# A graph layer and a routed expert layer on one core: a ring of 64 gathered tiles, uneven chunks, and 48 tiles gathered ahead

## The chip, the core and the metric

The kernel runs on one core of a Trainium2 chip. The metric is the device time of one execution in microseconds (us). Engines are named as in the profile: PE (TensorE, matrix products), DVE (VectorE), ACT (ScalarE), POOL (GpSimd), SP (SyncE, which here only issues transfers). Each works through its own list of instructions in order; they meet only at semaphores.

## What is computed

A graph layer, then a feed-forward layer with eight experts of which each node takes two, both with a residual:

```python
# N = 6250 nodes, D = 256, E = 106250 edges sorted by dst, self-loops included
def _L0_gnn_ref(x, edge_index, edge_weight, node_lock, W, b):
    W_eff = W with entries below a threshold per input column set to 0
    h = x @ W_eff.T
    lock = locked[dst] | (src == dst)
    msg = edge_weight[:, None] * h[src]
    norm_feat_msg = jnp.linalg.norm(msg, axis=1)
    mask0 = (norm_feat_msg < 0.1 * mean(norm_feat_msg)) & ~lock
    msg = jnp.where(mask0[:, None], 0.0, msg)
    return jax.ops.segment_sum(msg, dst, num_segments=n) + b

def _L0_ffn_ref(x, gamma, beta, Wr, br, W1, b1, W2, b2):
    xn = layernorm(x) * gamma + beta
    logits = xn @ Wr + br                       # 8 experts
    top_vals, top_idx = jax.lax.top_k(logits, 2)
    w = softmax(top_vals)
    return sum over the two experts e of w_e * (gelu(xn @ W1[e] + b1[e]) @ W2[e] + b2[e])   # H = 512

x = x + _L0_gnn_ref(_layernorm(x), ...)
x = x + _L0_ffn_ref(_layernorm(x), ...)
```

(Shortened; the lines that are not code say what the code does.)

## The kernel before

**Units.** Edges lie in 831 tiles of 128 (`TILES`). Nodes lie in 49 windows of 128. Since edges are sorted by target, a window's edges are some 17 neighbouring tiles. A *column* is one pair of tile and window: for it ACT makes a weight row (`keep`, L1064), DVE turns that into a 128x128 matrix S that holds the edge weight where an edge's target is a node of the window (`hots`, L1356), and PE multiplies S with the tile's gathered rows of h and adds into the window's sum in PSUM (`add_up`, L1165). Windows go in seven *chunks* of 7; each has 132 columns (18 per window and 6 spare), 924 in all. The table of tile and window per column is made on the chip by POOL.

**First part** (up to about 287 us): edge records, the histogram of target and source for the threshold (DVE L499 to L506, PE L596), layer norm, h = x W, whose rows are stored by seven transfers of SP (L712). POOL makes the column table and adds the bias (L471) and then has nothing to do. A block of the program ends when all engines have come to its end.

**Second part.** A general round (`gen_...`), which in this case is done once and adds nothing, comes first. Then one loop counts g through the columns and beyond them; on each engine it places the work of that g in the engine's list. POOL's list is made by lots of 8 tiles: `gather_lot` fetches a tile's 128 rows of h by an indirect DMA (L1005) into a ring `G` of 40 tiles, and waits once per lot until PE has used up what stood in those 8 places. DVE prepares a lot's coefficients (`lot`) before the first column that may need it, and waits there for all eight gathers of the lot.

**Experts.** When a chunk's sums are complete, DVE adds them to the chunk's rows (`evict`, L1364); while it does so PE can't begin the next chunk. Rows are normed, routed and counted at fixed columns behind the chunk's end (`TOP_AT`, `COUNT_AT`, `PLACE_AT`); then POOL writes each row twice into slots sorted by expert (`scatter`, L1017, two DMAs per window, after a wait for DVE's `pos_slot`). From 54 columns behind the chunk's end (`MOE_AT`) one expert tile of 128 slots is begun every 5 columns (`PACE`): SP loads its rows and its W1, PE turns the rows (L1205), makes the hidden layer (L1216) and the output (L1229), SP stores it. A chunk has 2*7+8 = 22 tiles, 154 in all. Then POOL fetches each row's two results (`gather_outputs`, L1030, part 0 and part 1), and DVE adds them with their weights (`combine`, L1479). All of POOL's DMAs stand in one list:

```python
for q in range(LOTS):
    gather_lot(q)
    for c in range(CHUNKS - 1):
        if q == (STARTS[c + 1] * EACH + 56) // LOT:
            scatter(c)
    for c in range(CHUNKS - 2):
        for part in range(2):
            if q == (STARTS[c + 2] * EACH + 72 + 22 * part) // LOT:
                gather_outputs(c, part)
```

The lines of the profile are those of the kernel before; its functions follow.

## Time and profile before

| | us |
|---|---|
| median of 3 runs | 1966.49 (1958.7 to 1967.09) |
| the profiled execution, its own time | 1961.82 |
| its span, first to last instruction | 1959.6 |
| PE busy | 1394.5 (71%) |
| POOL busy | 1092.2 (56%) |
| DVE busy | 931.6 (48%) |
| ACT busy | 730.1 (37%) |

The page's busy time counts an instruction itself. On POOL there are 0.30 us between a DMA instruction and the next (shown as idle, released by "issue") even when nothing is waited for, so its busy share understates how full it is. "PEclk" is the clock granted to TensorE as a share of 2.4 GHz. A row of the timeline shows start, duration, engine, line, operation, and in brackets the idle time of the engine before it and what ended it.

### The profile page before, as it was taken

To read this page: it belongs to the slowest core of one execution; us is meant where nothing else is said; L and a number is where in the kernel's file an instruction comes from. 1 tells how busy PE (TensorE), PEld (TensorE's weight loads), DVE (VectorE), ACT (ScalarE), POOL (GpSimd) and SP (SyncE) were. 2 spreads that over 40 slices of the span, in tenths; PEclk is the share of its full clock that TensorE was granted. 3 is DMA by queue.
4 is the path that set the end of the run, shared out by engine and by line. 5 is a ranking of instruction groups with operands and counts; after the bars stand their busy time and mean duration, and the time that the engine had idled before them with its cause. 6 is when DMAs were issued, how large, how long until landed. Compare 5 with 4: busy or idle time off the path is not lost. (4 is left out here: it accounts for less than half of the span.)

```text
span 1959.6 us, 30368 instructions
## 1 busy us (share of the span) xinstructions
PE 1394.5 (71%) x7510; PEld 1188.1 (61%) x7517; DVE 931.6 (48%) x2874; ACT 730.1 (37%) x1984; POOL 1092.2 (56%) x1163
## 2 busy tenths in 40 slices
PE   2647972665639985778868877688857885889494
PEld 2546861444428874667747766577746774778483
DVE  7988872443334534445434444344434444444132
ACT  0643410333324543435433443344433452444121
POOL 2871004777567646766476746775577747730412
PEclk7778975777579988889969988789989997989697
DMA  5001116933437754667546664667456754654474
GB/s 165 1 1 38 56 50 239 357 105 106 131 126 215 220 171 132 200 180 220 150 163 211 208 187 139 202 208 227 143 175 216 229 157 148 211 161 140 164 251 133
DMA packets 195707, 320.14 MB, mean 163 GB/s; under 512 B 25552, under 2 KB 122049, under 8 KB 195426
## 3 DMA queue, kind: packets, MB, share of 16 engines
q1 hardware_dynamic: 146162, 183.03, 28.5%
q0 software_dynamic: 49392, 135.37, 23.3%
q8 instruction: 60, 0.98, 0.2%
q14 instruction: 93, 0.76, 0.1%
HBM read 253.25 MB, written 65.05 MB: 162 GB/s over the span
## 5 line engine op out<-in xcount | busy, mean ns | idle before, releaser
L1005 POOL DMA_INDIRECT big<-h_rows,scratch x831 | 795.8, 958 | 386.7 <-issue 239.5
L1165 PE MATMUL ps<-big 128*128 x1848 | 579.4, 441 | 362.6 <-DVE big L1356 362.4
L1165 PEld LDWEIGHTS ps<-big 128*128 128x128 f32 x1848 | 372.0, 220 | 463.9 <-issue 417.7
L1064 ACT ACTIVATE big<-scratch,coef 128x128 f32 x924 | 391.2, 488 | 659.3 <-DVE coef L1343 457.5
L1356 DVE SCALAR_TENSOR_TENSOR big<-nodes,coef,big 128x128 f32<-128x128 f32 x924 | 305.1, 349 | 488.6 <-ACT big L1064 403.1
L1216 PEld LDWEIGHTS ps<-xTt,big 128*128 128x128 f32 x2464 | 319.6, 204 | 12.2 <-issue 3.8
L1216 PE MATMUL ps<-xTt,big 128*128 128x128 f32 x2464 | 320.7, 287 | 2.9 <-ACT hidT L1101 2.9
L1229 PE MATMUL ps<-acc,hidT 128*128 x1232 | 303.3, 390 | 16.1 <-issue 8.1
L1229 PEld LDWEIGHTS ps<-acc,hidT 128*128 128x128 f32 x1232 | 237.5, 196 | 53.5 <-issue 20.7
L1101 ACT ACTIVATE hidT<-ps,param_cols 128x128 f32<-128x128 f32 x616 | 175.2, 366 | 211.2 <-PE ps L1216 207.4
L1017 POOL DMA_INDIRECT slot_inputs<-scratch,pos_slot x98 | 96.4, 984 | 148.6 <-DVE pos_slot L1433 120.9
L1030 POOL DMA_INDIRECT acc<-slot_outputs,pos_got x98 | 98.5, 1005 | 132.6 <-DMA slot_outputs<-yrow 59.9
L596 PE MATMUL ps<-partA,big 128*128 128x147 bf16 x832 | 121.1, 315 | 35.7 <-DVE partA L506 35.6
L1336 DVE COPY coef<-scratch 128x8 f32<-128x8 f32 x104 | 19.7, 189 | 251.7 <-DMA big<-h_rows,scratch 251.6
L596 PEld LDWEIGHTS ps<-partA,big 128*128 128x128 bf16 x832 | 97.6, 120 | 55.7 <-DVE partA L506 40.9
L1456 DVE TENSOR_SCALAR xTt<-ps,param_cols 128x128 f32<-128x128 f32 x308 | 111.4, 403 | 33.1 <-PE ps L1205 32.9
L1467 DVE TENSOR_TENSOR yrow<-ps,acc 128x256 f32<-128x256 f32 x154 | 64.8, 420 | 119.4 <-PE ps L1229 92.8
L1205 PE MATMUL ps<-ident,acc 128*128 128x128 f32 x308 | 64.4, 294 | 35.6 <-DMA acc<-slot_inputs 34.0
L1205 PEld LDWEIGHTS ps<-ident,acc 128*128 128x128 f32 x308 | 45.4, 152 | 55.4 <-DMA acc<-slot_inputs 36.6
L991 POOL COPY gen_idx<-scratch 128x2 int32 x1 | 0.6, 608 | 133.1 <-issue 133.1
L506 DVE TENSOR_TENSOR partA<-oneA,w_parts 128x2352 bf16<-128x2352 bf16 x52 | 72.7, 1398 | 0.0
L626 PE MATMUL ps<-WT,xT 128*128 128x256 f32 x196 | 49.1, 391 | 26.6 <-DVEq L559 26.6
(253 smaller groups left out, 1000.1 us busy)
## 6 DMA issues: line engine op xcount, KB each, us to landing
big<-in_L_ffn_W_dram SPq DMA_DIRECT2D x154, 512.0 KB, 4.1
acc<-slot_inputs SPq DMA_DIRECT2D x154, 128.0 KB
slot_outputs<-yrow SPq DMA_DIRECT2D x154, 128.0 KB
big<-h_rows,scratch POOLq DMA_INDIRECT x831
scratch<-rows SPq DMA_DIRECT2D x14, 896.0 KB, 7.2
h_rows<-scratch SPq DMA_DIRECT2D x7, 899.5 KB, 4.7
rows<-acc SPq DMA_DIRECT2D x1, 6272.0 KB, 25.3
rows<-scratch SPq DMA_DIRECT2D x7, 896.0 KB, 6.5
```

Of the source, the lines that this page charges most:

```text
L596: last = pe.matmul(ps[:, 5, 0:3 * WINDOWS], oneB[:, s, t // INNER, :, t % INNER], partA[:, s, t // INNER, :, :, t % INNER].rearrange("p a ...
L1005: nc.gpsimd.indirect_dma_start(G[:, t % RING, :], None, h_dram, bass.IndirectOffsetOnAxis(ap=src_rows[:, t, 0:1], axis=0)).then_inc(gather ...
L1017: nc.gpsimd.indirect_dma_start(xs_dram[c % 2], bass.IndirectOffsetOnAxis(ap=pos_slot[:, k, j:j + 1], axis=0), xg[:, j, :], None).then_inc( ...
L1030: nc.gpsimd.indirect_dma_start(y_got[:, j, :], None, ys_dram[c], bass.IndirectOffsetOnAxis(ap=pos_got[:, c, part, j:j + 1], axis=0)).then_ ...
L1064: act.activation(keepw[:, g % KEEP, :], lockc[:, c % 2, bass.ds(win * P, P)], ACT.Identity, scale=coef[:, 1, bass.ds(slot, 1)], bias=coef[ ...
L1101: last = act.activation(hidT[:, n % 2, k, :], ps[:, HID, k * P:(k + 1) * P], ACT.Gelu, bias=b1T[:, bass.ds(expert * HC + k, 1)])
L1165: pe.matmul(psf[:, bass.ds(win * D, D)], S[:, g % HOTS, :], G[:, bass.ds(slot, 1), 0:D].rearrange("p a d -> p (a d)"), start=False, stop=F ...
L1205: last = pe.transpose(ps[:, XT, k * P:(k + 1) * P], xrow[:, n % XS, k * P:(k + 1) * P], ident[:, :])
L1216: last = pe.matmul(ps[:, HID, h * P:(h + 1) * P], w1_now[:, n % XS, k, h * P:(h + 1) * P], xTt[:, n % 2, k, :], start=(k == 0), stop=(k == ...
L1229: last = pe.matmul(ps[:, Y, 0:D], hidT[:, n % 2, k, :], w2_sb[:, bass.ds(expert * (HC * D) + k * D, D)], start=(k == 0), stop=(k == HC - 1))
L1356: dve.scalar_tensor_tensor(S[:, g % HOTS, :], nodes[:, bass.ds(win * P, P)], coef[:, 2, bass.ds(slot, 1)], keepw[:, g % KEEP, :], ALU.is_e ...
L1456: last = dve.tensor_scalar(xTt[:, n % 2, k, :], ps[:, XT, k * P:(k + 1) * P], gamma_col[:, k:k + 1], beta_col[:, k:k + 1], ALU.mult, ALU.add)
```

## The change

It makes the ring 64 tiles long and lets POOL wait per gather instead of per lot. To have room, the buffers beside the ring move or shrink: one buffer of rows `xc` instead of two, `xg` and `xo` in the same place for the first four chunks (so ACT's norm of chunk c now waits for the store of chunk c-2), the column table in two halves loaded chunk by chunk, and for the last three chunks buffers that lie in the ring, which is free by then. The chunks have 5, 8, 8, 8, 8, 7 and 5 windows; the number of columns stays 924. A chunk has 2n+7 tiles (17, 23, 23, 23, 23, 21, 17, together 147), one per 6 columns, from 66 columns behind the chunk's end, and later where the chunk before has not begun its last. POOL gathers the first 48 tiles at the end of the first part, when all of h is stored.

```diff
-RING = 40
+RING = 64
+EARLY = 6
...
-    SIZES = [GROUP] * GROUPS
+    SIZES = [5, 8, 8, 8, 8, 7, 5]
+    MOST = max(SIZES)
...
-    MOE_AT, PACE = 54, 5
+    MOE_AT, PACE = 66, 6
     HID_AT, OUT_AT, LATE = PACE + 1, 2 * PACE + 2, 4
-    MTILES = [2 * n + EXPERTS for n in SIZES]
+    MTILES = [2 * n + EXPERTS - 1 for n in SIZES]
...
-    TURN_AT = [COL0[c + 1] + MOE_AT + PACE * (n - FIRST[c]) for n, c in enumerate(CHUNK_OF)]
-    COMBINE_AT = [COL0[c + 2] + 88 if c + 2 <= CHUNKS else TOTAL + COLS + 88 for c in range(CHUNKS)]
-    END = COMBINE_AT[CHUNKS - 1] + 60
+    TURN_AT = []
+    for n, c in enumerate(CHUNK_OF):
+        soonest = COL0[c + 1] + MOE_AT
+        TURN_AT.append(max(soonest, TURN_AT[-1] + PACE) if n else soonest)
+    DONE_AT = [TURN_AT[FIRST[c + 1] - 1] + OUT_AT + LATE + 2 for c in range(CHUNKS)]
+    SHARED = CHUNKS - 3
+    COMBINE_AT = [[COL0[c + 2] + 97, COL0[c + 2] + 123] for c in range(SHARED)]
+    COMBINE_AT += [[TOTAL + 46, TOTAL + 76], [DONE_AT[CHUNKS - 2] + 12, DONE_AT[CHUNKS - 2] + 32],
+                   [DONE_AT[CHUNKS - 1] + 12, DONE_AT[CHUNKS - 1] + 13]]
...
                         at = acc[:, k * GROUP:(k + 1) * GROUP, :]
                         g.tensor_tensor(at, at, bias_b[:, :].unsqueeze(1).to_broadcast([P, GROUP, D]), ALU.add)
+
+                    pool.wait_ge(h_out, GROUPS * 16)
+                    for t in range(EARLY * LOT):
+                        nc.gpsimd.indirect_dma_start(
+                            G[:, t, :], None, h_dram,
+                            bass.IndirectOffsetOnAxis(ap=src_rows[:, t, 0:1], axis=0)
+                        ).then_inc(gathered[t // LOT], 16)
...
+            xc, xg = row_sized(0), row_sized(1)
...
+            ends = big[:, 0:5 * MOST * D].rearrange("p (a j d) -> p a j d", a=5, j=MOST)
+            xo = [xg] * SHARED + [ends[:, a] for a in range(3)]
+            got_rows = lambda c, part: y_got if c < SHARED else ends[:, 3 + part]
...
-            TOP_AT, COUNT_AT, PLACE_AT, EXP_AT, SOFT_AT = 33, 35, 38, 42, 46
+            TOP_AT, COUNT_AT, PLACE_AT, EXP_AT, SOFT_AT = 30, 32, 35, 38, 42
+            GATHERS_AT = 92
...
-                    pool.wait_ge(gen_done, 1)
-
                     def gather_lot(q):
-                        if q >= RING // LOT:
-                            pool.wait_ge(added_up, columns_on(LOT * (q - RING // LOT) + LOT - 1))
+                        if q == RING // LOT - 1:
+                            pool.wait_ge(gen_done, 1)
                         for t in range(LOT * q, min(LOT * q + LOT, TILES)):
+                            if t >= RING and columns_on(t - RING) > columns_on(t - RING - 1):
+                                pool.wait_ge(added_up, columns_on(t - RING))
                             nc.gpsimd.indirect_dma_start(
...
-                    for q in range(LOTS):
+                    for q in range(EARLY, LOTS):
                         gather_lot(q)
                         for c in range(CHUNKS - 1):
-                            if q == (STARTS[c + 1] * EACH + 56) // LOT:
+                            if q == (STARTS[c + 1] * EACH + 60) // LOT:
                                 scatter(c)
-                        for c in range(CHUNKS - 2):
+                        for c in range(SHARED):
                             for part in range(2):
-                                if q == (STARTS[c + 2] * EACH + 72 + 22 * part) // LOT:
+                                if q == (STARTS[c + 2] * EACH + GATHERS_AT) // LOT + part:
                                     gather_outputs(c, part)
+                    gather_outputs(SHARED, 0)
                     scatter(CHUNKS - 1)
-                    for c in range(CHUNKS - 2, CHUNKS):
+                    gather_outputs(SHARED, 1)
+                    for c in range(SHARED + 1, CHUNKS):
                         for part in range(2):
                             gather_outputs(c, part)
...
+                            if 2 <= c < SHARED + 2:
+                                act.wait_ge(stored, 16 * (c - 1))
-                        act.activation(xg[:, j, :], xc[:, c % 2, j, :], ACT.Identity, scale=sc[:, 0, j:j + 1],
+                        act.activation(xg[:, j, :], xc[:, j, :], ACT.Identity, scale=sc[:, 0, j:j + 1],
```

The column table takes uneven chunks into account, which adds some thirty small operations and seven wider ones to POOL's list in the first part.

How POOL's list of DMAs changes, first where the second part begins (`scratch` holds the source numbers, `big` the ring; before, the list from the end of the first part on):

```order
L471 TENSOR_TENSOR acc<-acc,bias_b 128x1792 x7
L389 UNCONDITIONAL_BRANCH
...
L996 DMA big<-h_rows,gen_idx 128x257 x2
...
L1005 DMA big<-h_rows,scratch 128x257 x176
L1017 DMA slot_inputs<-scratch,pos_slot 3072x256 x14
```

and after the change:

```order
L494 TENSOR_TENSOR acc<-acc,bias_b 128x1792 x7
L498 DMA big<-h_rows,scratch 128x257 x48
L402 UNCONDITIONAL_BRANCH
...
L1046 DMA big<-h_rows,gen_idx 128x257 x2
...
L1055 DMA big<-h_rows,scratch 128x257 x104
L1067 DMA slot_inputs<-scratch,pos_slot 3200x256 x10
```

The branch is the end of the first part: 48 of the gathers now stand ahead of it. The first scatter comes after 152 tiles instead of 176.

Next POOL's list over one chunk in the middle (before, from one scatter to the next):

```order
L1017 DMA slot_inputs<-scratch,pos_slot 3072x256 x14
L1005 DMA big<-h_rows,scratch 128x257 x16
L1030 DMA acc<-slot_outputs,pos_got 128x256 x7
L1005 DMA big<-h_rows,scratch 128x257 x24
L1030 DMA acc<-slot_outputs,pos_got 128x256 x7
L1005 DMA big<-h_rows,scratch 128x257 x80
```

and after the change:

```order
L1067 DMA slot_inputs<-scratch,pos_slot 3200x256 x16
L1055 DMA big<-h_rows,scratch 128x257 x32
L1085 DMA acc<-slot_outputs,pos_got 128x256 x8
L1055 DMA big<-h_rows,scratch 128x257 x8
L1085 DMA acc<-slot_outputs,pos_got 128x256 x8
L1055 DMA big<-h_rows,scratch 128x257 x96
```

The two parts of the result gathers now stand 8 tiles apart, not 24, and further from the scatter.

Last SP's list where the rows of the last chunk's first tile are loaded (the row that waits for `sent`), before:

```order
L951 DMA acc<-slot_inputs 128x256 [waits turned4]
L955 ISA [waits hid_up]
L955 DMA big<-in_L_ffn_W_dram 128x2x512
L960 DMA slot_outputs<-yrow 128x256 [waits y_down] x6
L951 DMA acc<-slot_inputs 128x256 [waits turned4,sent]
```

and after the change:

```order
L997 DMA acc<-slot_inputs 128x256 [waits turned4]
L1001 ISA [waits hid_up]
L1001 DMA scratch<-in_L_ffn_W_dram 128x2x512
L1006 DMA slot_outputs<-yrow 128x256 [waits y_down]
L997 DMA acc<-slot_inputs 128x256 [waits turned4,sent]
```

Before, six results of the chunk before are stored in a row ahead of that load, that is, its last tiles are done before the last chunk's first is loaded. Now loads of both chunks follow each other with one result between them. Of the 147 tiles 34 now stand behind the last column, 17 of each of the last two chunks; before it were 28 of 154, 6 and 22.

## Rows read from the trace of the kernel before

**Rows 1.** The profile's page: its span, and busy us, share and instructions by engine

```profile
span 1959.6 us, 30368 instructions
PE 1394.5 (71%) x7510; PEld 1188.1 (61%) x7517; DVE 931.6 (48%) x2874; ACT 730.1 (37%) x1984; POOL 1092.2 (56%) x1163
```

**Rows 2.** Instructions by line: busy us, mean ns | idle us before, and its releasers

```profile
L1005 POOL DMA_INDIRECT big<-h_rows,scratch x831 | 795.8, 958 | 386.7 <-issue 239.5 <-PE ps L1165 125.8 <-DVEq L1302 17.5
L1017 POOL DMA_INDIRECT slot_inputs<-scratch,pos_slot x98 | 96.4, 984 | 148.6 <-DVE pos_slot L1433 120.9 <-issue 27.7
L1030 POOL DMA_INDIRECT acc<-slot_outputs,pos_got x98 | 98.5, 1005 | 132.6 <-DMA slot_outputs<-yrow 59.9 <-DVE scratch L1479 47.8 <-issue 25.0
```

**Rows 3.** Timeline of DVE: start us, us taken; the emptying of the sums (L1364)

```profile
1128.70 2.02 DVE L1364 TENSOR_TENSOR scratch<-scratch,ps 128x1792 f32<-128x1792 f32 x1 [3.42 <-PE ps L1165]
1346.59 2.02 DVE L1364 TENSOR_TENSOR scratch<-scratch,ps 128x1792 f32<-128x1792 f32 x1 [3.43 <-PE ps L1165]
1772.81 2.02 DVE L1364 TENSOR_TENSOR scratch<-scratch,ps 128x1792 f32<-128x1792 f32 x1 [3.43 <-PE ps L1165]
```

**Rows 4.** By stretch: us, each engine's busy us, PEclk, DMA share, GB/s

```profile
1129.00:1347.00 218.00, 166.84 (x900) 143.83 (x900) 95.58 (x356) 88.85 (x241) 142.43 (x148) 0.87 0.60 189
```

**Rows 5.** Timeline of POOL inside that chunk: the instructions that had to wait

```profile
1138.74 0.95 POOL L1005 DMA_INDIRECT big<-h_rows,scratch  x1 [8.36 <-PE ps L1165]
1153.20 0.94 POOL L1005 DMA_INDIRECT big<-h_rows,scratch  x1 [4.53 <-PE ps L1165]
1168.76 0.94 POOL L1005 DMA_INDIRECT big<-h_rows,scratch  x1 [5.87 <-PE ps L1165]
1182.44 1.09 POOL L1005 DMA_INDIRECT big<-h_rows,scratch  x1 [3.99 <-PE ps L1205]
1198.85 1.00 POOL L1017 DMA_INDIRECT slot_inputs<-scratch,pos_slot  x1 [6.56 <-DVE pos_slot L1433]
1278.85 0.94 POOL L1030 DMA_INDIRECT acc<-slot_outputs,pos_got  x1 [3.32 <-DVE scratch L1479]
```

**Rows 6.** By stretch, columns as in Rows 4: 36 columns after a chunk's end

```profile
1128.70:1187.60 58.90, 48.60 (x274) 42.25 (x274) 27.31 (x100) 29.17 (x78) 28.23 (x31) 0.91 0.61 185
```

**Rows 7.** End of the first part: last h stores, their landing, last DVE step, first gather

```profile
246.55 14.83 SPq L712 DMA_DIRECT2D h_rows<-scratch  x2
h_rows<-scratch SPq DMA_DIRECT2D x7, 899.5 KB, 4.7
286.62 0.16 DVE L574 TENSOR_SCALAR thr<-ps 128x1 f32<-128x1 f32 x1 [0.73 <-PE ps L638]
310.94 0.94 POOL L1005 DMA_INDIRECT big<-h_rows,scratch  x1 [17.50 <-DVEq L1302]
```

**Rows 8.** Timeline of POOL in the first part: one operation, twice

```profile
65.29 2.91 POOL L429 TENSOR_SCALAR scratch<-scratch,first 7x132 f32<-7x132 f32 x1
70.08 0.61 POOL L429 TENSOR_SCALAR scratch<-scratch,first 7x132 f32<-7x132 f32 x1
```

**Rows 9.** First part: POOL's last table step, and ScalarE's first row of h

```profile
117.68 0.44 POOL L463 CAST scratch<-scratch 7x132 int32<-7x132 f32 x1
159.30 0.37 ACT L679 COPY scratch<-ps 128x256 f32<-128x256 f32 x1 [27.56 <-PE ps L626]
```

**Rows 10.** Timeline of POOL: the last gather of h rows

```profile
1734.54 0.95 POOL L1005 DMA_INDIRECT big<-h_rows,scratch  x1 [0.30 <-issue]
```

**Rows 11.** Timeline of PE behind the last column: counts, two tiles, last product

```profile
1809.65 0.33 PE L1190 MATMUL ps<-both,before 128*128 128x64 f32 x2
1899.37 1.95 PE L1216 MATMUL ps<-xTt,big 128*128 128x128 f32 x16
1921.77 1.95 PE L1216 MATMUL ps<-xTt,big 128*128 128x128 f32 x16
1929.79 1.99 PE L1229 MATMUL ps<-acc,hidT 128*128 x8 [0.83 <-DVE yrow L1467]
```

**Rows 12.** DMA issues: out<-in, size, us to landing

```profile
rows<-scratch SPq DMA_DIRECT2D x7, 896.0 KB, 6.5
```

More of the change, by code:

```diff
@@ L120, in gnn_moe_kernel @@
         odd = sb("odd", [P, 1])
+        away = sb("away", [P, 1])
+        G = big[:, 0:RING * HROW].rearrange("p (u d) -> p u d", u=RING)
+        gathered = [sem(f"gathered{q}") for q in range(RING // LOT)]
         tab_made, tab_out = sem("tab_made"), sem("tab_out")
@@ L720, in gnn_moe_kernel @@
         RPAR = EXPERTS * HC + 2 * KC
-        LB = GROUP + 1
         with ExitStack() as c2:
@@ L1401, in choose @@
                         windows = slice(STARTS[c], STARTS[c + 1])
+                        step(dve.memset(both[:, n, :], 0.0))
                         step(dve.tensor_tensor(both[:, 0:n, :], hot[:, 0, 0:n], hot[:, 1, 0:n], ALU.add))
```

246 lines of the change are left out of this document (136 added, 110 removed).

## The prediction

> **What bounds the kernel now.** The page comes first. PE is busy 71% of the span and POOL 56% [rows 1], which points at PE. Two things speak against reading it so. A DMA instruction on POOL takes 0.958 us and has 0.30 us behind it in which nothing is waited for (239.5 us for 831 gathers), so one gather costs 1.26 us of POOL, a scatter 1.28, a result gather 1.30 [rows 2]. And the second part must be read by chunk. Between two emptyings of the sums lie 132 columns and 217.9 us [rows 3]; PE's matmuls are busy 166.8 us of the stretch [rows 4], POOL issues 119 gathers, 14 scatters and 14 result gathers, 119 x 1.26 + 14 x 1.28 + 14 x 1.30 = 186 us. Neither is full, POOL nearer so.
>
> The missing 32 us are POOL's waits [rows 5]. Four gathers wait for PE to free places of the ring: 8.36 + 4.53 + 5.87 + 3.99 = 22.8 us. The scatter waits 6.56 us for DVE's slots, a result gather 3.32 us for DVE's sum. 186 + 33 is the whole chunk. So POOL sets the pace, with waits in it. They come in turns. Just behind a chunk's end PE has routing and a tile every five columns and runs 36 columns in 58.9 us with matmuls busy 48.6 [rows 6]: PE is the slower one, and POOL stands at the full ring. Then come 18 us of scatter, PE catches up, and for the rest PE stands behind POOL. A ring of 40 can't carry work from the one stretch to the other: a lot may start only when the columns of its 8 places are done with 7 tiles of margin, 26 tiles ahead of the columns, while DVE wants a whole lot 7 tiles early, some 20 ahead with the landing.
>
> **The change, part by part**, on the clock of the profiled execution.
>
> *End of the first part.* The last h store is issued by 261.4 us and such a store lands in 4.7, so h is complete at 266.1 [rows 7]. POOL then issues 48 gathers: 60.5 us, to 326.6. The block's last step on DVE ended at 286.8 [rows 7], so all other engines now wait some 40 us for POOL. That is the price of this edit, and nothing hides it. While DVE builds its one-hot matrices, POOL is hindered: the same table operation took 2.91 us beside them and 0.61 us beside the norm's statistics [rows 8]. These builds go on for the first 19 us of the gathers. Bounds: no loss, or all gathers put off to 286.8, 20.7 us; I take 6, about five gathers, since between two builds one gather gets in. The part ends at 332.6.
>
> *Table work.* About thirty more operations of some 0.35 us and seven wider ones make POOL's table about 22 us later than 117.7 [rows 9]. It is hidden: SP needs it before it stores h, and ACT's first row of h comes at 159.3 [rows 9], 20 us after. Were that cover gone, each further us would delay h. Cost nothing.
>
> *General round.* From DVE's last step to POOL's first gather are 310.9 - 286.8 = 24.2 us [rows 7]; so POOL goes on at 356.8. But 8 more gathers no longer wait for that round, and go in its shadow. At 356.8 POOL has 56 tiles; before it would have had 36. The early gathers thus save POOL 60 + 10 us of work for 46 us of delay.
>
> *POOL's list to the last gather.* 775 gathers x 1.26 = 976; scatters of six chunks, 88 x 1.28 = 113; results of four chunks, 58 x 1.30 = 75. Sum 1164, to 1520.8. Before it were 831, 84 and 70.
>
> *Waits in it.* The ring's: a gather may now be 57 tiles ahead. PE falls behind by (58.9 - 34 x 1.26) / 1.26 = 13 tiles after a chunk's end [rows 6], fewer at one tile per six columns, so the lead goes from about 20 to about 32: no wait at the ring. Takes away 22.8 per chunk. The scatter's: it stands 66 tiles behind the chunk's start and its slots come 3 columns sooner than before; it waits if POOL leads by more than 33 tiles. Bounds 0 and 6.56 [rows 5]; I take 2.5, six times. The results': the combine stands at column 97, tile 92, and part 1 at tile 106, a distance of 14; before it was column 88 and tile 97, again 14. So 3.3 [rows 5], four times, bounds 0 and 10 (a lot's 8 gathers less between the parts). With 2 us at the start: 30 us. Last gather at 1551.
>
> *To the last column.* Before, the last gather ended at 1735.5 [rows 10] and the sums were emptied at 1772.8 [rows 3]: 37.3. The same distance in columns: emptied at 1588.
>
> *Behind the last column.* Six tiles together with the routing took from 1772.8 to 1809.7 [rows 11], 36.9 us. Before, the chunk's tiles were then used up while POOL scattered; now 11 are left, and they cover scatter and loads. A tile there takes (1921.77 - 1899.37) / 6 = 3.73 us [rows 11]. 28 tiles: 104.5. After the last product, begun at 1929.79 and taking 1.99 [rows 11], came 27.8 us with 14 result gathers; now 10: 22.6. Together 164.0 against 186.8 before.
>
> *Fewer tiles* (147 for 154) take 7 x 3.7 = 26 us from PE; off the path except where counted. SP's and DVE's lists lose the same.
>
> Sum: 1588 + 164 = 1752 us span; the execution's own time is 2.2 over its span, 1754, against 1961.8. The median shown is 4.7 above this execution, so as a median 1757.
>
> **The rivals.**
>
> *A. As summed: POOL nearly without waits, 1757.* For it: the sum of before closes to a few us. POOL would be full for 97% of the second part's columns.
>
> *B. PE becomes the bound.* What the ring lets PE put off must be done some time. The worst pace seen is 58.9 us per 36 columns, 1.64 each [rows 6], with routing and the emptying's gap in it. From column 162 (first tile) at 492 us the other 762 columns at that pace end at 1739; with 164 and 7 to the median 1910. Against it: only a quarter of a chunk has routing, and six columns per tile are lighter. PE's matmuls were busy 166.8 us in 132 columns [rows 4], 1.26 each and 190 in a chunk of 150, with a tile too many; POOL's list for it is 136 x 1.26 + 16 x 1.28 + 16 x 1.30 = 213 us. It decides if PE needs over 1.42 us per column.
>
> *C. The early gathers don't start before DVE ends.* Then they begin at 286.8 and everything is 14.7 us later: 1772. The rows show hindering, not standing still [rows 8]. The Trainium skill (SBUF — State Buffer, section "SBUF: two separate sides") says that DMAs of GpSimd can't write their descriptors while VectorE runs in a two-port mode and fully block until it ends; by it this rival would hold. The trace has no gather beside such a build, so it is open.
>
> *D. Slower than before, by the shared row buffer.* ACT writes a chunk's normed rows where the results of two chunks before are summed, and waits for their store; ACT's weight rows for all columns stand queued behind. The store's place is column 126 of a chunk, the norm's is 34 columns later, about 50 us, and such a transfer takes 6.5 [rows 12]. To be worse than before, it would need (1966 - 1757) / 4 = 52 us at each of four chunks, beyond the 50 of cover: stores 100 us late. It decides only if DVE's combine is held up by POOL that long. Nothing in rows of before shows such a delay.
>
> **How the numbers follow.** A 0.65, B 0.14, C 0.15, D 0.06. Low end: A with no waits in POOL's list, no hindering, and the last columns 10 us closer: 1757 - 46, 1711; taken as 1712. High end: A with the bounds up, 6 x 4.1 for the scatters, 4 x 6.7 for the results, 15 for the hindering (C lies here too), 66 in all, and 3 us left at the ring in each of six chunks: 1841; taken as 1840. B's end and D lie outside. A measurement of this kernel tells about 0.5%, 10 us, from no change. Faster by more: A, B, C, 0.94; within: 0.02, slower 0.04, both from D.
>
> **What would show it.** In the new profile: the second part's first SP issue near 333, not 287; gathers of the first part at 1.26 us each (1.26 x 48 = 60), longer where DVE builds; POOL with no gather that waits over 1 us for PE; busy share of POOL up, PE's granted clock at or above 0.87 in the middle [rows 4]; last gather at 1551, last emptying at 1588, 164 us behind it; PE without a gap between the last two chunks' tiles. Wrong it would be by gathers that wait at the ring in most chunks (B), by ACT waiting for `stored` (D), or by scatters and result gathers that wait over 10 us each: the summed waits of POOL are the softest term.

## The result and the profile after

| | median, us | span of the profiled execution | last gather | last emptying | behind it |
|---|---|---|---|---|---|
| before | 1962.64 (1958.7 to 1967.09, 4 runs) | 1959.6 | 1735 | 1772.8 | 186.8 |
| predicted | 1757 (1712 to 1840) | 1752 | 1551 | 1588 | 164.0 |
| after | 1879.47 (1876.12 to 1886.55, 4 runs) | 1874.4 | 1658 | 1693.1 | 181.3 |

The ratio is 0.958, 95% interval 0.9563 to 0.9596. The change saves 83 us; the forecast was 209 and its range is missed. Lines of the changed kernel: gathers L1055, the early ones L498, scatter L1067, result gathers L1085, weight rows L1120, S L1410, column matmuls L1222, emptying L1418, combine L1534.

The page of the changed kernel, its span and busy times, answering [rows 1]:

```profile
span 1874.4 us, 29883 instructions
PE 1365.6 (73%) x7328; PEld 1158.1 (62%) x7335; DVE 922.0 (49%) x2858; ACT 725.6 (39%) x1956; POOL 1116.6 (60%) x1201
```

POOL did not become full: it is busy 24 us more than before in a span 85 us shorter. Groups of its instructions in the changed kernel (count | busy us, mean ns | idle before, with its releasers), as [rows 2]:

```profile
L1055 POOL DMA_INDIRECT big<-h_rows,scratch x783 | 750.5, 958 | 268.0 <-issue 173.3 <-PE ps L1222 88.9 <-DVEq L1357 5.5
L1067 POOL DMA_INDIRECT slot_inputs<-scratch,pos_slot x98 | 96.9, 989 | 159.1 <-DVE pos_slot L1488 131.4 <-issue 27.4 <-DVE big L1534 0.3
L1085 POOL DMA_INDIRECT acc<-slot_outputs,pos_got x58 | 55.2, 952 | 19.2 <-issue 17.1 <-DVE scratch L1534 2.1
L498 POOL DMA_INDIRECT big<-h_rows,scratch x48 | 49.2, 1026 | 108.2 <-DMA h_rows<-scratch 93.8 <-issue 14.3
```

At the ring the 88.9 us put down to PE are 212 gaps, all but one of the usual 0.3; the long one is 24.6 us before tile 64, at the start. (The 5.5 us put down to DVE stand before tile 56 and are the wait for the general round.) So the ring's waits inside the chunks are gone, as forecast. The scatter's are not: 131.4 us for seven, where before six of 3.7 to 8.8 and the last chunk's 79.3 made 120.9 [rows 2]. Less the usual 0.3 each, the six that are on the way to the last gather went from 40 to 109. The timeline of POOL in the changed kernel (start, us, then the idle time before) has them one per chunk:

```profile
936.57 1.00 POOL L1067 DMA_INDIRECT slot_inputs<-scratch,pos_slot  x1 [22.35 <-DVE pos_slot L1488]
...
1172.20 1.00 POOL L1067 DMA_INDIRECT slot_inputs<-scratch,pos_slot  x1 [22.69 <-DVE pos_slot L1488]
```

(the other four: 1.9, 17.2, 23.2 and 23.1). The last gather ahead of the first row shown:

```profile
913.27 0.95 POOL L1055 DMA_INDIRECT big<-h_rows,scratch  x1 [0.30 <-issue]
```

That gather, 51 us after the sums were emptied at 862.35, is of tile 66 of the chunk, behind which the scatter stands. PE was at column 24, tile 22: a lead of 44 tiles. It had been 25 at the emptying and 31 when the chunk's first column ran, 7.4 us later. POOL then stood until PE and DVE came to column 35 with the slots.

By stretch, in the changed kernel: whole chunks, then the 36 columns after the emptying and the other 114 of one chunk (columns as in [rows 4]).

```profile
862.35:1096.30 233.95, 181.81 (x967) 155.55 (x968) 105.89 (x394) 99.11 (x267) 161.02 (x168) 0.90 0.63 193
1096.30:1331.01 234.71, 185.63 (x967) 159.27 (x968) 106.05 (x393) 98.80 (x266) 161.14 (x169) 0.88 0.63 192
...
1693.14:1874.40 181.26, 143.02 (x958) 129.93 (x956) 64.68 (x194) 49.71 (x156) 48.01 (x50) 0.93 0.66 212
```

```profile
862.35:939.10 76.75, 56.04 (x298) 48.66 (x299) 33.68 (x127) 34.23 (x87) 41.35 (x44) 0.87 0.58 174
939.10:1096.30 157.20, 125.77 (x670) 106.89 (x670) 72.21 (x268) 64.88 (x180) 119.67 (x124) 0.91 0.66 202
```

The sum of a chunk closes as it did before: 136 x 1.26 + 16 x 1.28 + 16 x 1.30 = 213 us of POOL's list and 22.4 of waiting are 235. The 36 columns took 76.8 us where the prediction has 58.9 from [rows 6]. But that stretch of before holds 33 columns, not 36: counted on PE's column matmuls (L1165, two per column), the one of number 36 begins 66.7 us after the emptying. The stretch of before with 36 columns:

```profile
1128.70:1195.40 66.70, 55.64 (x321) 48.67 (x320) 31.38 (x117) 31.93 (x85) 32.01 (x34) 0.92 0.58 176
```

So like for like the changed kernel takes 10 us more, with PE's matmuls busy 56.0 us (298 of them, at a granted clock of 0.87) for 55.6 (321 at 0.92): all of the 10 is idle time of PE. By its waits, PE stands 18.1 us for S of DVE (before 10.4), DVE 28.1 us for ACT's weight rows (27.6), and ACT 17.1 us for PE's hidden layers ahead of its gelu (2.0). No run here changes that order, so the cause of the 10 us is not shown.

The start of the second part. SP, ACT and POOL in the changed kernel:

```profile
360.93 0.38 SPq L950 DMA_DIRECT2D rows<-acc  x1
361.34 18.04 SPq L953 DMA_DIRECT2D scratch<-lock_row  x2
```

```profile
387.48 3.96 ACT L1120 ACTIVATE scratch<-scratch,coef 128x128 f32 x10 [122.00 <-issue]
```

```profile
270.59 1.78 POOL L498 DMA_INDIRECT big<-h_rows,scratch  x1 [93.85 <-DMA h_rows<-scratch]
...
333.20 0.95 POOL L498 DMA_INDIRECT big<-h_rows,scratch  x1 [0.30 <-issue]
340.44 0.53 POOL L1041 COPY gen_idx<-scratch 128x2 int32 x1 [6.29 <-issue]
...
395.54 0.94 POOL L1055 DMA_INDIRECT big<-h_rows,scratch  x1 [24.60 <-PE ps L1222]
```

The early gathers end at 334, close to the 332.6 of the forecast. But the first column (here and below: its weight row on ACT) is at 388, at once behind the lock rows that ACT's weights need; these rows wait on SP's queue behind the store of all rows to HBM (6.4 MB), which itself waits for the general round. With 64 tiles in the ring and no column begun, POOL stands.

### The profile page after: what moved, and what is told of

The parts are those of the page before. It is cut to its first block, busy times and chain, and to the rows that moved or that the text cites. A ratio compares the mean times of both kernels' runs of the same rounds, so it can differ in the third digit from the quotient of the medians.

```text
span 1874.4 us, 29883 instructions
## 1 busy us (share of the span) xinstructions
PE 1365.6 (73%) x7328; PEld 1158.1 (62%) x7335; DVE 922.0 (49%) x2858; ACT 725.6 (39%) x1956; POOL 1116.6 (60%) x1201
## 4 chain that ended last, share of the span: by engine, by line
PE 32%; DVE 7%; issue 7%; ACT 5%; DMA 5%; POOL 3%; DVEq 2%; ACTq 1%; SPq 0%; POOLq 0%
PE ps L1273 11%; PE ps L1222 10%; PE ps L1286 8%; DMA big<-h_rows,scratch 3%; ACT scratch L1120 3%; POOL big L1055 2%; DVE scratch L1410 2%; DVEq L876 2%; ACT hidT L1159 1%; PE ps L1262 1%; ACTq L1120 1%; POOL big L1085 1%; PE ps L1240 1%; ACTq L876 1%; DVEq L1410 1%
## 5 line engine op out<-in xcount | busy, mean ns | idle before, releaser
L1055 POOL DMA_INDIRECT big<-h_rows,scratch x783 | 750.5, 958 | 268.0 <-issue 173.3
L1222 PE MATMUL ps<-big,scratch 128*128 x1848 | 558.1, 425 | 290.0 <-DVE scratch L1410 289.5
L1120 ACT ACTIVATE scratch<-scratch,coef 128x128 f32 x924 | 386.6, 485 | 558.7 <-DVE coef L1397 327.7
L1222 PEld LDWEIGHTS ps<-big,scratch 128*128 128x128 f32 x1848 | 351.8, 209 | 395.2 <-issue 359.3
L1410 DVE SCALAR_TENSOR_TENSOR scratch<-nodes,coef,scratch 128x128 f32<-128x128 f32 x924 | 305.6, 350 | 517.4 <-ACT scratch L1120 437.1
L1273 PEld LDWEIGHTS ps<-xTt,w_now 128*128 128x128 f32 x1568 | 213.9, 214 | 5.1 <-issue 0.2
L1273 PE MATMUL ps<-xTt,w_now 128*128 128x128 f32 x1568 | 215.3, 297 | 0.0
L1067 POOL DMA_INDIRECT slot_inputs<-scratch,pos_slot x98 | 96.9, 989 | 159.1 <-DVE pos_slot L1488 131.4
L1085 POOL DMA_INDIRECT big<-slot_outputs,pos_got x40 | 37.9, 946 | 134.2 <-DMA slot_outputs<-yrow 55.0
L498 POOL DMA_INDIRECT big<-h_rows,scratch x48 | 49.2, 1026 | 108.2 <-DMA h_rows<-scratch 93.8
L1273 PEld LDWEIGHTS ps<-xTt,scratch 128*128 128x128 f32 x784 | 105.5, 211 | 2.4
L1273 PE MATMUL ps<-xTt,scratch 128*128 128x128 f32 x784 | 106.3, 294 | 0.0
L532 DVE TENSOR_TENSOR big<-big,bcol 128x2048 bf16<-128x2048 bf16 x52 | 71.8, 1381 | 0.0
```

Of the source, the lines that this page charges most:

```text
L532: dve.tensor_tensor(oneB[:, s], each(iota_t[:, :, :], P), across(bcol[:, bass.ds(at, BATCH)], P), ALU.is_equal)
L1055: nc.gpsimd.indirect_dma_start(G[:, t % RING, :], None, h_dram, bass.IndirectOffsetOnAxis(ap=src_rows[:, t, 0:1], axis=0)).then_inc(gather ...
L1067: nc.gpsimd.indirect_dma_start(xs_dram[c % 2], bass.IndirectOffsetOnAxis(ap=pos_slot[:, k, j:j + 1], axis=0), xg[:, j, :], None).then_inc( ...
L1120: act.activation(keepw[:, g % KEEP, :], lockc[:, c % 2, bass.ds(win * P, P)], ACT.Identity, scale=coef[:, 1, bass.ds(slot, 1)], bias=coef[ ...
L1222: pe.matmul(psf[:, bass.ds(win * D, D)], S[:, g % HOTS, :], G[:, bass.ds(slot, 1), 0:D].rearrange("p a d -> p (a d)"), start=False, stop=F ...
L1273: last = pe.matmul(ps[:, HID, h * P:(h + 1) * P], w1_now[n % XS][:, k, h * P:(h + 1) * P], xTt[:, n % 2, k, :], start=(k == 0), stop=(k == ...
```

## The experiments

Each is measured against the kernel before on the same chip; those runs of before had medians of 1961 to 1967. The changed kernel is 0.958.

**1. No early gathers.**

```diff
-EARLY = 6
+EARLY = 0
```

> The changed kernel without the 48 gathers in the first part (EARLY = 0). Theory 1 (the early gathers hold all other engines 50 us and win nothing, because ScalarE's first weight row waits for the lock rows, which land 27 us after the general round whatever has been gathered): the first column runs near 341 us instead of 388, POOL no longer waits 24 us at the ring behind tile 64, and the median falls by 25 to 45 us, to about 1845. Rival (the early gathers shorten POOL's list, as the prediction had it): the median rises by 20 to 30 us, to about 1905.

Measured: 1858.74 us, 0.9471 (0.944 to 0.9503), 21 us less than with the change. The first column is at 345 instead of 388, and no gather waits at the ring over 0.3 us. The first emptying is 21 us sooner (436.8 for 458.0), the last only 11 (1681.8): the scatter waits of 22 us are still there. The 48 early gathers were a loss. The expectation had the mechanism right and the gain, 25 to 45 us, a little high.

**2. Lock rows ahead of the large store.**

```diff
                     sp.wait_ge(gen_done, 1)
-                    sp.dma_start(acc_dram.rearrange(...), acc[:, 0:WINDOWS, :]).then_inc(rows_kept, 16)
...
                     lock_row(0)
                     lock_row(1)
+                    sp.dma_start(acc_dram.rearrange(...), acc[:, 0:WINDOWS, :]).then_inc(rows_kept, 16)
```

> The changed kernel with the two loads of lock rows issued ahead of the 6.3 MB store of the rows instead of behind it. Theory 1: the first column comes at about 371 us instead of 388, POOL's wait of 24 us at the ring shrinks to about 8, and the median falls by 10 to 17 us. Rival (the start is set by the table or by the first lots' coefficients): first column and median unchanged within 3 us.

Measured: 1866.67 us, 0.9511 (0.9479 to 0.9543), 13 less. SP and ACT in this kernel:

```profile
361.39 0.81 SPq L952 DMA_DIRECT2D scratch<-lock_row  x2
362.64 0.38 SPq L964 DMA_DIRECT2D rows<-acc  x1
```

```profile
372.96 3.96 ACT L1120 ACTIVATE scratch<-scratch,coef 128x128 f32 x10 [107.11 <-issue]
```

Two small loads take 0.81 us to issue instead of 18.04, and the first column comes 14.5 us sooner. The wait at the ring is down from 24 us to 10, in two pieces. All of that is lost again by the second part's end (last emptying 1692.6 against 1693.1; five scatter waits of 21.6 to 25.1). The profiled execution of this run is its slowest, 1873.97, and that of the changed kernel its fastest, 1876.12; so the expected 10 to 17 us came in the median, but where they come from these two profiles do not tell.

**3. and 10. The scatter one or two lots later.**

```diff
-                            if q == (STARTS[c + 1] * EACH + 60) // LOT:
+                            if q == (STARTS[c + 1] * EACH + 76) // LOT:
```

(76 in run 3, 68 in run 10.)

> The changed kernel with each scatter 16 tiles later in POOL's list (60 becomes 76). Theory 2 (POOL leads by more than the scatter's place allows, and its wait of 22 us per chunk for DVE's slots is lost time): the six waits of 17 to 23 us fall to under 5 each and the median falls by 50 to 90 us. Rival (PE is the bound in the columns behind a chunk's end; POOL's wait there only shows that it is ahead): the waits move to the ring or to the next part of POOL's list, and the median changes by less than 20 us.

> The changed kernel with each scatter 8 tiles later, half of the step that gave 47 us. By Theory 2 each of the waits of some 22 us gets shorter by 8 gathers of 1.26 us, 10 us in each of five chunks: waits of about 12 us and a median lower by 25 to 45 us. If the place had a threshold instead (one lot more or less for the tiles' loads), the gain would be near none or near all of the 47.

Measured: 76: 1832.68 us, 0.9355 (0.9312 to 0.9397), 47 less; 68: 1839.55, 0.9379 (0.9353 to 0.9405), 40 less. POOL's groups with 76:

```profile
L1067 POOL DMA_INDIRECT slot_inputs<-scratch,pos_slot x98 | 96.8, 987 | 60.8 <-DVE pos_slot L1488 31.0 <-issue 29.8
L1085 POOL DMA_INDIRECT acc<-slot_outputs,pos_got x58 | 58.4, 1007 | 45.1 <-DVE scratch L1534 29.9 <-issue 15.2
```

The wait for slots falls from 131.4 to 31.0, of which most is the last chunk's. 28 us come back as a new wait: part 1 of the result gathers waits for DVE's combine of part 0 (2.1 to 29.9). The waits fell as expected; the gain is 3 us short of the 50 to 90 of run 3's expectation, and inside the 25 to 45 of run 10's. The scatter's place is the largest single piece of the miss. In run 3 POOL hardly stands in the first 36 columns, and they still take 76.5 us (849.1 to 925.6).

**4. and 6. The ring alone, with the scatter as it is and with the scatter later** (both without early gathers, which a ring of 40 can't hold).

```diff
-RING = 64
-EARLY = 6
+RING = 40
+EARLY = 0
```

> The changed kernel with a ring of 40 tiles again and no early gathers (32 tiles is all that would fit ahead), to be compared with the run without early gathers at 64. If the ring of 64 carries work from one stretch to the other, this one is 60 us or more slower than that, with ring waits of some 20 us per chunk; if the gain of the change comes from the chunks, the pace and the fewer tiles, it is under 20 us slower.

> A ring of 40 and no early gathers as in the earlier run, now with the scatters 16 tiles later. Theory 2 says that the ring of 64 is worth little only because the scatter's place stops POOL first. Then with the scatter out of the way a ring of 40 stops POOL instead: 1870 falls by less than 10 us, so that the ring is worth about 50 us here. Rival (the ring never matters): it falls by 40 to 50 us, to about 1825.

Measured: 1870.04, 0.9533 (0.95 to 0.9565), only 11 more than run 1 which has the ring of 64; and 1892.58, 0.9638 (0.9607 to 0.967), with the scatter at 76. POOL's groups in run 4:

```profile
L1055 POOL DMA_INDIRECT big<-h_rows,scratch x831 | 796.5, 958 | 370.6 <-PE ps L1222 200.2 <-issue 168.1 <-PE ps L1262 2.3
L1067 POOL DMA_INDIRECT slot_inputs<-scratch,pos_slot x98 | 97.1, 991 | 50.6 <-issue 29.5 <-DVE pos_slot L1488 21.0
```

With 40 places some 115 us of waits stand at the ring and none at the scatter but the last; with 64 the ring has none and the scatter 107. The sum is nearly the same: the longer ring by itself only moved the wait. Of run 4's two alternatives the waits fit the first and the time the second. The two edits need each other. A later scatter costs 22 us with 40 places (run 6 expected a fall of up to 10) and gains 47 with 64 (that one with the early gathers). Run 5 below has 64 places, the later scatter and the lock rows first, and is 80 us faster than run 6: that bounds what the ring is worth once the scatter stands right.

**5. and 11. Edits 1, 2 and 3 together; then also chunk 5's combine later.**

> The changed kernel with all three edits that helped alone: no early gathers (-21 us), lock rows first (-13), scatters 16 tiles later (-47). If the three times are lost one after the other, as Theories 1 and 2 have it, the gains nearly add: 1800 us, between 1793 and 1812, with the first column near 330 us. If one bound stands behind all of them (rival: PE), they overlap and the result stays above 1820.

> The three edits together (1813 us) and the later sum of the second to last chunk. Adds what that does alone: 1803 to 1808 us by Theory 3, unchanged by its rival.

Measured: 1812.87, 0.9243 (0.9211 to 0.9274), and 1812.2, 0.9246 (0.922 to 0.9272). By themselves the three gained 21, 13 and 47 us, 81 in all. Together they make 67, just short of the expected 1793 to 1812 us, and run 11 adds nothing to it, as its rival had it (1803 to 1808 us otherwise). The first column is at 331.5, 13 us sooner than in run 1, but the first emptying is where it was in run 1 (437.1 for 436.8): without early gathers POOL's list sets the first chunk, and edit 2 wins nothing there. What POOL still waits for in run 5 is the result gathers, 35.8 us.

**7., 8. and 9. One tile more per chunk; a tile per five columns; chunk 5's combine later.**

```diff
-    MTILES = [2 * n + EXPERTS - 1 for n in SIZES]
+    MTILES = [2 * n + EXPERTS for n in SIZES]
```

```diff
-    MOE_AT, PACE = 66, 6
+    MOE_AT, PACE = 66, 5
```

```diff
-    COMBINE_AT += [[TOTAL + 46, TOTAL + 76], [DONE_AT[CHUNKS - 2] + 12, DONE_AT[CHUNKS - 2] + 32],
+    COMBINE_AT += [[TOTAL + 46, TOTAL + 76], [DONE_AT[CHUNKS - 2] + 36, DONE_AT[CHUNKS - 2] + 56],
```

> The changed kernel with 2n+8 expert tiles per chunk again, 154 in all, still one per six columns. POOL as the bound: only the tiles behind the last column count, 36 instead of 34 or one more than that, so the median rises by 4 to 12 us. PE as the bound everywhere: 7 tiles of 3.7 us, 26 us or more.

> The changed kernel with one tile per five columns again (66, 5). It moves tiles of the last two chunks ahead of the last column: 26 to 29 then stand behind it instead of 34, worth up to 8 x 3.7 = 30 us there; against it PE gets slower in the first 36 columns of a chunk, where it is late anyway: one tile more, some 4 us for each of five chunks, which POOL's wait for the scatter passes on in full. Net: the median falls by 0 to 15 us. If the pace of six is what lets PE follow, it rises by over 20 us.

> The changed kernel with the sums of the second to last chunk's results placed 24 columns later in the lists of DVE and SP (DONE_AT + 36 and + 56 instead of + 12 and + 32). Theory 3: behind the last column DVE stands 8.6 us over two tiles in front of result gathers that have not landed, with the next tiles' steps queued behind it; that goes, the stretch from the last emptying to the end falls from 181 to about 172, the median by 6 to 10 us. Rival (the tiles' loads are late there anyway, DMA share 0.77 to 0.88): less than 3 us.

Measured: 1878.96 (0.9564, 0.9537 to 0.9591), 1887.85 (0.9609, 0.9569 to 0.9648) and 1875.66 (0.9543, 0.9512 to 0.9574). Seven tiles of PE cost nothing that can be seen (4 to 12 us more were expected). The pace of five is 8 us slower by the medians, 6 by the ratios, with intervals that overlap, where 0 to 15 us less were expected. The combine's place gives nothing clear (6 to 10 us expected, under 3 by the rival), though a stall of 5.5 us of PE behind the last column was put down to it.

**12. Parts of the result gathers apart**, on top of run 11.

```diff
-    COMBINE_AT = [[COL0[c + 2] + 97, COL0[c + 2] + 123] for c in range(SHARED)]
+    COMBINE_AT = [[COL0[c + 2] + 97, COL0[c + 2] + 130] for c in range(SHARED)]
...
-                                if q == (STARTS[c + 2] * EACH + GATHERS_AT) // LOT + part:
+                                if q == (STARTS[c + 2] * EACH + GATHERS_AT) // LOT + 2 * part:
```

> The kernel of the run before, with part 1 of the result gathers two lots behind part 0 instead of one (in chunks 0 to 3) and its sum on DVE at column 130 instead of 123. POOL's wait of 7 to 8 us for DVE's first sum, in three chunks, should shrink to under 2, and the slow twelve columns behind column 96 (28 us) get faster: the median falls by 10 to 20 us if POOL is the bound there. Rival (the wait comes back as PE's or DVE's for the gathers): within 5 us.

Measured: 1778.62, 0.9076 (0.9049 to 0.9103), 34 less than run 11, where 10 to 20 were expected. It is the size of the wait that it takes away: the result gathers waited 33.8 us for DVE's combine in run 11 and 1.9 here. POOL's group in run 11:

```profile
L1085 POOL DMA_INDIRECT acc<-slot_outputs,pos_got x58 | 58.4, 1007 | 49.0 <-DVE scratch L1534 33.8 <-issue 15.3
```

A chunk of 150 columns is down to 215.7 us (1044.2 - 828.5), against 213 us of POOL's list. By stretch in this kernel, the 36 columns after the emptying and the other 114:

```profile
828.52:903.80 75.28, 55.02 (x298) 47.75 (x298) 33.52 (x127) 34.82 (x88) 57.30 (x60) 0.89 0.69 206
903.80:1044.25 140.45, 124.72 (x670) 108.36 (x670) 72.13 (x267) 64.35 (x177) 106.86 (x110) 0.94 0.68 211
```

**13. The same edit alone on the changed kernel.**

> The changed kernel (1879.5) with only the second part of each result gather two lots later, and the combine of that part seven columns later. Theory one: the stretch from column 97 to 108 of each chunk, in which POOL stands at the second part's gathers and DVE at the combine, is a loss of its own, since TensorE's gaps there are not made good later: 1845 to 1860, some 5 us less in each of the four chunks in which it showed. Theory two: what is won there is only more lead for POOL, which it gives up again at the scatter of the next chunk, where it stands 22 us in this version: 1870 to 1880, and scatter waits longer than 22 us. The run with four edits in place could not tell these apart, since its scatter no longer waited.

Measured: 1870.51, 0.9525 (0.9482 to 0.9568), 9 less, where it had been 34. POOL's groups:

```profile
L1067 POOL DMA_INDIRECT slot_inputs<-scratch,pos_slot x98 | 96.2, 981 | 151.1 <-DVE pos_slot L1488 123.4 <-issue 27.7
```

The scatter still waits 17.5 to 21.7 us in five chunks. The changed kernel had no wait at the result gathers to win (2.1 us in all, where run 11 had 33.8), so there was little for this edit to take away, and the scatter's waits fell by 8.0 us, about what the median gained. Theory two holds in size; its account, that POOL wins a lead there and gives it up in scatter waits of over 22 us, does not.

**14. Even chunks.**

```diff
-    SIZES = [5, 8, 8, 8, 8, 7, 5]
+    SIZES = [7] * 7
...
-    COMBINE_AT += [[TOTAL + 46, TOTAL + 76], [DONE_AT[CHUNKS - 2] + 12, DONE_AT[CHUNKS - 2] + 32],
+    COMBINE_AT += [[TOTAL + 46, TOTAL + 70], [DONE_AT[CHUNKS - 2] + 12, DONE_AT[CHUNKS - 2] + 32],
```

> The changed kernel (1879.5) with seven chunks of 7 tiles in place of 5, 8, 8, 8, 8, 7, 5 (and the first combine of chunk 4 six columns closer so that the order still works out). If the sizes are a term of their own: the last chunk now has 42 columns whose two results are summed behind the last column rather than 30, so the tail is some 5 to 10 us longer, and one chunk's emptying is no different: 1885 to 1895. If they matter little, because a chunk ends as often as before and the scatter wait is the same whatever the size: 1870 to 1889. The scatter wait is expected at 20 to 24 us in each chunk but the first in both cases.

Measured: 1907.92, 0.9715 (0.9687 to 0.9743), 28 more, beyond both expectations. The last emptying is 24 us later (1717.2 for 1693.1), what is behind it 7 longer. The scatter waits sum to 158.2 us for 131.4, with 29 to 33 each in the last three chunks. But the run changes more than the sizes. A scatter's place is rounded to lots of 8 tiles: with sizes 5, 8, 8, 8, 8, 7 the scatters come 67 or 68 tiles behind the chunk's start, with sizes of 7 they come 65, 66, 67 and 68 tiles behind it, and then 61 and 62. These last two are the waits of 29.5 and 32.9 us, 62.4 together where the changed kernel has 46.3. The result gathers also wait for the combine, 17.5 us for 2.1. So the 28 us are an upper bound of what the sizes by themselves carry; by the two rounded places alone some 16 of them are the scatter's (an estimate from these waits).

**15. Sixteen early gathers**, on top of run 12.

```diff
-EARLY = 0
+EARLY = 2
```

> The version with parts apart (1778.6), but with 16 of the 64 tiles gathered in the first part of the program instead of none. 16 gathers of 1.03 us take 16 us of POOL from 270.6 on, and end at 287, before DVE's last step of the first part at 287 to 291, for which POOL waits anyway. If early gathers are free so long as they end before that: 1770 to 1779, since the ring then holds more tiles when the first column starts. If they hinder DVE's steps beside them, or if nothing waits for tiles there: 1778 to 1785, and the first column starts no earlier than 331.

Measured: 1763.1 us (1757.35 to 1766.91), 0.8972 (0.8953 to 0.8992): 15 less than run 12, beyond the 1770 to 1779 expected, and the fastest of all. Its page and POOL's groups:

```profile
span 1755.6 us, 29883 instructions
PE 1352.7 (77%) x7328; PEld 1151.6 (66%) x7335; DVE 930.9 (53%) x2858; ACT 727.1 (41%) x1956; POOL 1124.4 (64%) x1201
```

```profile
L1055 POOL DMA_INDIRECT big<-h_rows,scratch x815 | 787.3, 966 | 248.4 <-issue 184.4 <-PE ps L1222 63.7 <-DMA slot_outputs<-yrow 0.3
L1067 POOL DMA_INDIRECT slot_inputs<-scratch,pos_slot x98 | 96.5, 985 | 52.9 <-issue 28.3 <-DVE pos_slot L1488 24.3 <-DMA slot_outputs<-yrow 0.3
L498 POOL DMA_INDIRECT big<-h_rows,scratch x16 | 18.7, 1168 | 99.3 <-DMA h_rows<-scratch 94.8 <-issue 4.6
```

The first column is at 332 as in run 12, but chunk 0 ends 16 us sooner (422.3 for 438.5), and that stays to the end. In this kernel POOL is nearly without waits, as rival A had it. From POOL's first gather of the second part at 303.6 its list is 815 x 1.26 + 88 x 1.28 + 58 x 1.30 = 1215 us, to 1519; its last gather is at 1510, since most gathers take 1.25. It waits about 3 us in all. That its median is close to the forecast 1757 is no merit of the forecast: five further edits made it so.

## Why the prediction was wrong

The frame was right: the time is POOL's list plus its waits, and that sum closes for before, after and runs 12 and 15. The sizes of two waits were wrong, the scatter's above all. Of the 122 us between 1752 and 1874:

| step | forecast | measured | difference |
|---|---|---|---|
| POOL goes on after the general round | 356.8 | 361.2 | +4 |
| POOL's list | 1164 | 1164 by the same counts | 0 |
| start wait | 2 | 24 | +22 |
| six scatter waits | 15 | 109 | +94 |
| result gathers | 13 | 2 | -11 |
| last gather to last emptying | 37.3 | 34 to 35 | -3 |
| behind it | 164.0 | 181.3 | +17 |

**The scatter wait: "it waits if POOL leads by more than 33 tiles ... I take 2.5, six times."** The rule was right, its inputs wrong. I had the lead go from 20 to 32, from the 58.9 us of [rows 6]. It was 25 at the emptying, 31 at the first column and 44 at the scatter. Three reads failed. First, the lead: before, at the emptying of 1128.70, the gather of tile 502 was the last issued and the next chunk starts at tile 476, so the lead was 26 already there. Second, 58.9 us are 33 columns and 36 take 66.7, so PE falls behind by (66.7 - 34 x 1.26) / 1.26 = 19 tiles and not 13. With these two, both from the trace of before, the same rule gives a lead of 45, 12 tiles too many, 15 us per scatter (an estimate); the 36 columns of the changed kernel, which take 76.8 us, make it 22. They take 76 in run 15 too, where POOL waits for nothing, so that is PE, ACT and DVE and not POOL. Columns with a lighter expert pace are not lighter there (run 8, with a tile per five columns, takes 70 to 79 us). Third, taking away a limit upstream (the ring) lets POOL run up to the next limit downstream; the bound of 6.56 per scatter was read in a kernel where the ring kept POOL from coming early. It was no upper bound. Runs 3 and 10 confirm that this was most of the miss: 47 us come back by the scatter's place alone, and the 28 that run 3 loses again at the result gathers go with run 12's edit. Runs 4 and 1 show that the ring without the later scatter is worth 11 us, not 22.8 per chunk.

**The early gathers: "save POOL 60 + 10 us of work for 46 us of delay."** The delay was read well: 334 for 332.6. What they save wasn't: with a ring of 64 and the first column held until 388, POOL had nothing left to do from 371 on and gave 24 us back. I had looked for what the block's end delays and not for what the first column waits for. It was there to be read in the timeline of SP of the kernel before:

```profile
310.69 0.37 SPq L905 DMA_DIRECT2D rows<-acc  x1
311.12 19.05 SPq L908 DMA_DIRECT2D scratch<-lock_row  x2
```

The first column came at 341, 30 us behind POOL's first gather. Runs 1 and 15 bound the edit: 48 cost 21 us, 16 gain 15.

**Rival C** (no early gather until DVE ends) is refuted: the first began at 270.6, 20 us before DVE's last step. In run 15 the first eleven of the 16 run beside DVE's builds and took 1.27 us each (0.99 to 2.12), the other five, behind the builds, 0.95. That is 3 us in all; the 6 us of hindering had the right order of size. The rule that I had weighed is for another kind of operation. The Trainium skill (SBUF — State Buffer, section "Who interferes with whom") says that tensor_tensor has no two-port mode, and infers that it takes only the read side of the shared ports while descriptors need the write side; the builds here are tensor_tensor, and the trace agrees in that the builds run for 16 us without a pause and the longest gather beside them took 2.12. I should have read which operations the rule names.

**Rival B** (PE the bound) did not come over a whole chunk: no wait at the ring inside a chunk, PE's matmuls busy 182 and 186 of 235 us, near the 190 that B and A shared. But in the first 36 columns it is what POOL waits for: 2.1 us per column, over the 1.42 that B named as the border and over the 1.64 that it took as the worst. The scatter's wait is where that shows, and the prediction had no path for it between A and B. **Rival D** did not either: nothing waited for a stored row buffer, and no chunk was slower than its list and waits.

**Table work at nothing** failed in its reason and not in its sum. I wrote that ACT's first row of h comes at 159.3 and covers the table. ACT's first row came at 147.9, and it did wait for the table:

```profile
147.91 0.37 ACT L709 COPY scratch<-ps 128x256 f32<-128x256 f32 x1 [16.56 <-SPq L741]
```

The 159.3 of before were late for a reason that the change took away by chance (last section). h was complete at 270.6 instead of 266.1 all the same, and that is the 4 us of the first line of the table above. The bias add, now later, runs beside the one-hot builds that DVE makes between the steps for h:

```profile
146.35 30.39 POOL L494 TENSOR_TENSOR acc<-acc,bias_b 128x1792 f32<-128x1792 f32 x7 [0.27 <-POOL scratch L486]
```

```profile
154.85 3.83 DVE L529 TENSOR_TENSOR oneA<-big,acol 128x784 bf16<-128x784 bf16 x1 [8.94 <-PE ps L626]
158.60 4.98 DVE L532 TENSOR_TENSOR big<-big,bcol 128x2048 bf16<-128x2048 bf16 x1
```

Five such builds took 23.3 us there, and take 4.9 alone. The seven stores of h began 12 us sooner than before (160.9 for 173.0) and took 105.0 us from the first issue to the last instead of 88.4. That the slower builds stretch them is argued from these times; no run separates it.

**Behind the last column.** The first 11 tiles with the routing took 50.8 us, and the next ones 3.73 each as forecast, but then PE waited:

```profile
1785.00:1796.00 11.00, 5.54 (x35) 4.89 (x34) 5.08 (x13) 1.41 (x6) 8.26 (x10) 0.91 0.84 299
```

```profile
1787.57 1.89 PE L1286 MATMUL ps<-acc,hidT 128*128 x8
1794.92 0.66 PE L1262 MATMUL ps<-ident,acc 128*128 128x128 f32 x2 [5.46 <-DVE xTt L1511]
1795.37 3.62 PE L1273 MATMUL ps<-xTt,w_now 128*128 128x128 f32 x16
```

The two tiles there took 9.59 and 6.36 us instead of 3.73, which is 8.5 of the 17 us; a tile more than counted was left at the emptying (3.7), and the finish after the last tiles took 24.2 us for 22.6. The rest are small gaps. I put the stall on DVE's combine of chunk 5, which waits for result gathers. Run 9 shows that it is the combine's: placed 24 columns later, that is four tiles, the stall comes four tiles later. But it is as long as before (9.88 and 6.22 us), and the stretch behind the last emptying is 180.5 us for 181.3. The result gathers had landed by then; DVE now waited for the load of the chunk's rows:

```profile
1807.67 2.86 DVE L1534 SCALAR_TENSOR_TENSOR big<-big,weight 128x256 f32<-128x256 f32 x7 [5.25 <-DMA big<-rows]
```

SP issues that load 8 columns ahead of the combine, which is 5 us here, and it landed 10.6 us after its issue. A combine later than both the gathers and the rows was not run.

**Fewer tiles, free of cost** was right (run 7).

**Open:** of the 83 us that the change does gain, the runs name at most 28 for the sizes (14), at most 8 for the pace (8), about 11 for the ring (4 against 1) and minus 21 for the early gathers (1). These were not taken away together, and do not add up to 83; 57 us or more belong to edits that were not undone one by one, such as the wait per gather, the new places of scatter and combine, and gathers that no longer wait for the general round.

## What to carry to other kernels

When an edit removes a wait of the engine that sets the pace, work out where it will be when it reaches its next wait, with its new lead; a wait measured while the old limit held it back is no upper bound. Count what a stretch holds (columns, tiles issued) before a rate is taken from it. A longer buffer and the place of the work behind it are one edit: here 11 us for the buffer alone, and together with the scatter, the result gathers and the start set right 116 us more than the change as it was. Before work is moved ahead of a start, find what the start itself waits for.

## What the runs showed of the hardware

**DVE and POOL take turns.** Four of DVE's steps on the weights, before, beside POOL's bias add (L471, seven operations in 29.31 us, 4.2 us each), and after the change, with POOL still at its table of narrow operations. Before:

```profile
135.89 4.21 DVE L553 SCALAR_TENSOR_TENSOR scratch<-WT 128x512 f32<-128x512 f32 x1
140.13 7.89 DVE L555 TENSOR_SCALAR scratch<-scratch,col 128x256 f32<-128x256 f32 x2
148.06 4.33 DVE L557 TENSOR_TENSOR scratch<-scratch,WT 128x512 f32<-128x512 f32 x1
```

After:

```profile
131.81 0.69 DVE L583 SCALAR_TENSOR_TENSOR scratch<-WT 128x512 f32<-128x512 f32 x1
132.54 0.92 DVE L585 TENSOR_SCALAR scratch<-scratch,col 128x256 f32<-128x256 f32 x2
133.49 0.69 DVE L587 TENSOR_TENSOR scratch<-scratch,WT 128x512 f32<-128x512 f32 x1
```

The same instructions take 0.69 us or 4.3, the length of one operation of POOL; the 128x256 ones 0.46 or 3.9. The Trainium skill (SBUF — State Buffer, section "SBUF: two separate sides") calls the shared port pair an exclusive lock that one engine holds for a whole instruction while the other blocks; these rows agree. The change's longer table thus moved the bias add off DVE's chain to h, and ACT's first row came 11 us sooner; the bias add then met the one-hot builds instead, which took 3.8 to 5.1 us for 0.6 to 1.4 (rows above). An indirect DMA of POOL beside the same builds is not held like that: 1.27 us for 0.95 in run 15.

**A large store delays small loads behind it on SP's queue**, in their issue: two lock rows took 18.04 us with the store of 6.4 MB ahead of them, 0.81 us without (run 2).

**TensorE's granted clock** was 0.88 and 0.90 in two middle chunks after, 0.87 in the 36 columns behind the emptying, 0.91 in the other 114 columns and 0.94 in the same 114 in run 12, where PE's matmuls were busy 89% of the time instead of 80%. Over the whole kernel the same 7328 matmul instructions took 1352.7 us in run 15 and 1365.6 after, with 0.873 and 0.854 granted. Behind the stall of 5.5 us near the end (rows above) the granted clock is 0.50 from 1795 to 1799, the lower level of 1.2 GHz, and 16 matmuls that take 1.95 us for the other tiles took 3.62.
